# Moving the three-part split, the layer norm and three products to GpSimd and the evictions of q, k, v and y to ScalarE in an attention and experts kernel

### What does this kernel compute?

```python
xn = layernorm(x)
qkv = xn @ Wqkv + bqkv                         # q, k, v by heads of 8
q = q * cos + rotate_half(q) * sin             # sin and cos come from the same table
k = k * cos + rotate_half(k) * sin
probs = softmax(einsum('bhqd,bhkd->bhqk', q, k) / sqrt(8))
att = einsum('bhqk,bhkd->bhqd', probs, v).merge_heads() @ Wout + bout
logits = silu(xn @ router_w1) @ router_w2
weights, idx = top_k(softmax(logits.T), 32)    # for each expert, over the tokens
weights = weights / (weights.sum() + 1e-9)
xe = xn[idx]
y = ((silu(xe @ w1) * (xe @ w2)) @ w3) * weights
out = x + att + scatter_add(idx, y)
```

### What does the change do?

- Layer norm (subtract the mean, multiply by the reciprocal deviation) goes from VectorE to GpSimd. GpSimd no longer adds the output bias to x; x is copied from HBM to the output by one transfer, and the bias (with the bias of v multiplied by Wout) is added to the attention's output on GpSimd.
- q, k and v leave PSUM by ScalarE (q and k with their bias). GpSimd multiplies q and k by the table and makes all three parts (ten instructions for a row). Before, VectorE did the multiplication and the high part, ScalarE the middle part, GpSimd the two subtractions.
- The normalised attention (onorm) and the weighting of the experts' output (ys) are computed by GpSimd; the experts' output leaves PSUM by ScalarE in two halves, as two tasks.
- The product with v is two steps behind, with 12 instead of 8 buffers for the probabilities, and is issued after the second instead of the third pair of scores of a step.
- The four scatter additions of an expert no longer wait for one another; the loops of the first phase are unrolled; some tasks and transfers are issued in another order.

```diff
-TASK_AT = {1: "q", 2: "k", 3: "v", 4: "c0", 5: "xe", 6: "gate0", 7: "value0", 9: "o", 10: "gate1", 11: "value1",
-           12: "c1", 14: "y"}
+TASK_AT = {1: "q", 2: "k", 3: "v", 4: "c0", 5: "xe", 6: "gate0", 7: "value0", 9: "gate1", 10: "value1", 11: "o",
+           12: "c1", 13: "y0", 14: "y1"}
...
 @block.sync
-                sp.dma_start(out_rows[bass.ds(b * S, S), :].rearrange("(t p) d -> p t d", p=P), xb[:, par]
-                             ).then_inc(xb_out[par], DMA)
...
+            phase1(first_rows, 0)
+            phase1(first_rows, 4)
             store_parts(0)
+            sp.dma_start(out_rows, rows).then_inc(out_in, DMA)
             phase1(first_rows, 8)
...
 @block.tensor
-                        if j == 2 and step:
-                            times_v((step - 1) // 16, (step - 1) % 16 // 4, (step - 1) % 4)
+                        if j == 1 and step >= 2:
+                            times_v((step - 2) // 16, (step - 2) % 16 // 4, (step - 2) % 4)
...
 @block.scalar
-            def middle_part(b, n):
-                nc.scalar.copy(split[:, n, 1, :], rest[:, n]).then_inc(middle_done, 1)
+            def save_qk(no, b, n):
+                act.wait_ge(misc_done, no + 1)
+                after(act, split_step, SPLIT_STEPS * (b - 1) + n + 1)
+                nc.scalar.activation(raw[:, n], misc, ACT.Identity, bias=bqk[:, n:n + 1]).then_inc(misc_free, 1)
+
+            def save_v(no, b, par):
+                act.wait_ge(misc_done, no + 1)
+                after(act, pv_done, 16 * (b - 1))
+                nc.scalar.copy(v_ones[:, par, :, :, 0:HD], misc.rearrange("p (k h d) -> p k h d", k=KB, h=HEADS)
+                               ).then_inc(misc_free, 1)
...
+                elif name[0] == "y":
+                    act.wait_ge(misc_done, no + 1)
+                    after(act, ys_made, b)
+                    t = 2 * int(name[1])
+                    nc.scalar.copy(y_raw[:, t:t + 2, :].rearrange("p t d -> p (t d)"), misc[:, t * P:(t + 2) * P]
+                                   ).then_inc(misc_free, 1)
...
 @block.vector
-            def layer_norm(b, par, u):
-            def scale_and_rotate(no, b, n):
-                nc.vector.scalar_tensor_tensor(full[:, n], misc, bqk[:, n:n + 1], emb, ALU.add, ALU.mult
-                                               ).then_inc(misc_free, 1)
-                nc.vector.tensor_copy(split[:, n, 0, :], full[:, n]).then_inc(high_done, 1)
-            def save_v(no, b, par):
-            def normalise(b):
...
 @block.gpsimd
+            def layer_norm(b, par, u):
+                pool.wait_ge(rstd_made, b + 1)
...
+                for t in range(T):
+                    last = nc.gpsimd.tensor_scalar(xn[:, u, t, :], xt[:, u, t, :], mean[:, par, t:t + 1],
+                                                   rstd[:, par, t:t + 1], ALU.subtract, ALU.mult)
+                last.then_inc(xn_made, 1)
...
+            def split_qk(b, first=0, end=SPLIT_STEPS):
+                for at in range(first, end):
+                    k, n = divmod(at, 2)
+                    high, middle, low = (split[:, n, part, :] for part in range(3))
+                    if k == 0:
+                        pool.wait_ge(misc_free, qk_task(b, n) + 1)
+                    else:
+                        pool.wait_ge(split_step, SPLIT_STEPS * b + at - 1)
+                    if k == 0:
+                        op = nc.gpsimd.tensor_tensor(full[:, n], raw[:, n], emb, ALU.mult)
+                    elif k == 1:
+                        after(pool, split_out, 6 * DMA * b)
+                        op = nc.gpsimd.tensor_copy(high, full[:, n])
+                    elif k == 2:
+                        op = nc.gpsimd.tensor_tensor(rest[:, n], full[:, n], high, ALU.subtract)
+                    elif k == 3:
+                        op = nc.gpsimd.tensor_copy(middle, rest[:, n])
+                    else:
+                        op = nc.gpsimd.tensor_tensor(low, rest[:, n], middle, ALU.subtract)
+                    op.then_inc(split_step, 1)
...
             for b in range(B):
-                if b + 2 < B:
-                    four_subtractions(b + 2)
                 if b > 0:
-                    pool.wait_ge(misc_free, TASK_NO[b - 1, "y"] + 1)
                     add_expert(b - 1)
-                    pool.wait_ge(misc_free, TASK_NO[b, "o"] + 1)
-                    add_attention(b - 1)
                 if b + 1 < B:
                     if b > 0:
                         pool.wait_ge(misc_done, TASK_NO[b - 1, "xe"] + 1)
                     gather(b + 1)
+                if b + 2 < B:
+                    split_qk(b + 2)
+                if b > 0:
+                    normalise(b - 1)
+                    add_attention(b - 1, TASK_NO[b, "o"])
```

More of the change, by code:

```diff
@@ L59, in v_task, with qk_task @@
     return TASK_NO[(None, "v") if b == 0 else (b - 1, "v")]
+def qk_task(b, n):
+    return TASK_NO[(None, ("q", "k")[n] + "1" * b) if b < 2 else (b - 2, "qk"[n])]
 def head(g, j):
@@ L124, in attention_and_experts @@
         bqk = sb("bqk", [P, 2])
-        bv_all = sb("bv_all", [P, D])
+        bv = sb("bv", [P, 1])
+        bv_wide = sb("bv_wide", [P, P])
         bout_all = sb("bout_all", [P, D])
-        xb = sb("xb", [P, 2, T, D])
+        bout_bv = sb("bout_bv", [P, D])
         xT = sb("xT", [P, 4, S])
@@ L176, in attention_and_experts @@
         att = sb("att", [P, T, D])
+        att_sum = sb("att_sum", [P, T, D])
         w12 = sb("w12", [P, 2, 2, FF])
@@ L185, in attention_and_experts @@
         hT = sb("hT", [P, NF, S])
+        y_raw = sb("y_raw", [P, T, D])
         ys = sb("ys", [P, T, D])
@@ L249, in attention_and_experts @@
         th_made = sem("th_made")
+        ys_made = sem("ys_made")
+        att_summed = sem("att_summed")
         gathered = [sem("gathered0"), sem("gathered1")]
@@ L287, in attention_and_experts @@
         block = ctx.enter_context(nc.Block())
-        N_CONSTS, N_WEIGHTS = 4, 3
+        N_CONSTS, N_WEIGHTS = 4, 4
         @block.sync
@@ L563, in times_v @@
                     last = nc.tensor.matmul(psum[32 * j:32 * j + 32, PV, :], v_ones[:, b % 2, i, head(g, j)[2], :],
-                                            probsT[:, 4 * (i % 2) + j, :], start=(i == 0), stop=(i == KB - 1))
+                                            probsT[:, 4 * (step % 3) + j, :], start=(i == 0), stop=(i == KB - 1))
                 last.then_inc(pv_done, 1)
@@ L579, in first_rows @@
                     pe.wait_ge(weights_in, DMA * N_WEIGHTS)
-                    pe.wait_ge(wqk_made, 2)
+                    pe.wait_ge(wqk_made, 3)
                     for n in range(2):
-                        last = nc.tensor.matmul(misc[:, n:n + 1], bqk_row[0:1, n, :], one[0:1, 0:1], start=True,
-                                                stop=True)
-                    last.then_inc(misc_done, 1)
+                        nc.tensor.matmul(misc[:, n:n + 1], bqk_row[0:1, n, :], one[0:1, 0:1], start=True, stop=True)
+                    nc.tensor.matmul(misc[:, P:P + D], bv_wide[:], wo[:], start=True, stop=True
+                                     ).then_inc(misc_done, 1)
                     pe.wait_ge(xT_kept, 1)
@@ L593, in _ @@
             phase1(first_rows)
-            phase1(route_body, 4)
-            with pe.Fori(2, B // 4) as i:
+            for i in range(1, B // 4):
                 phase1(route_body, 4 * i)
@@ L639, in task @@
                                      ).then_inc(misc_done, 1)
-                elif name == "y":
+                elif name[0] == "y":
                     start_task(no)
-                    for t in range(T):
+                    for t in range(2 * int(name[1]), 2 * int(name[1]) + 2):
                         for f in range(NF):
@@ L683, in route_body @@
             def route_body(b, par, u):
-                if is_row(b, 5) or is_row(b, 6):
-                    middle_part(0, b - 5)
+                if is_row(b, 3):
+                    act.wait_ge(misc_free, 1)
+                    save_qk(1, 0, 0)
+                elif is_row(b, 4):
+                    save_qk(2, 0, 1)
+                elif is_row(b, 5):
+                    save_v(3, 0, 0)
                 act.wait_ge(xT_done, b + 1)
@@ L701, in _ @@
             phase1(route_body)
-            phase1(route_body, 4)
-            with act.Fori(2, B // 4) as i:
+            for i in range(1, B // 4):
                 phase1(route_body, 4 * i)
@@ L734, in save_oT, with save_att @@
                 nc.scalar.copy(oT[:, g % 2], psum[:, PV, :]).then_inc(oT_made, 1)
+            def save_att(no, b):
+                act.wait_ge(misc_done, no + 1)
+                after(act, att_summed, b)
+                nc.scalar.copy(att[:].rearrange("p t d -> p (t d)"), misc).then_inc(misc_free, 1)
             def task(b, s):
@@ L746, in task @@
                     nc.scalar.copy(xe[:], misc).then_inc(misc_free, 1)
+                elif name == "q":
+                    save_qk(no, b + 2, 0)
+                elif name == "k":
```

(96 more changed lines are left out.)

100 lines of the change are left out of this document (31 added, 69 removed).

### Where does the old version spend its time?

How to read it: one execution, slowest core, us unless ns; L and a number is a source line. 1 busy time by engine, 2 the same in 40 slices (tenths; PEclk the granted TensorE clock), 3 DMA queues, 4 the chain that set the end, 5 groups by cost and what they waited for, 6 DMA issues and landing times.

```text
span 994.9 us, 15074 instructions
## 1 busy us (share of the span) xinstructions
PE 847.4 (85%) x5032; PEld 253.3 (25%) x5032; DVE 833.2 (84%) x1568; ACT 656.5 (66%) x1274; POOL 303.4 (30%) x268
## 2 busy tenths in 40 slices
PE   5664849999999999999999999999999999999880
PEld 2211102222323232322222222222322232323220
DVE  6977788999888888888889898989898989898510
ACT  2233006777777777777777777777777777787870
POOL 4542105022423232332333232323332333232212
PEclk9888558999999999999999999999999999999995
DMA  6698512446363626363727273636454454622212
GB/s 198 180 298 217 155 36 86 74 109 103 111 112 87 132 66 149 64 159 57 164 49 172 36 169 53 163 59 144 79 138 85 108 102 105 104 54 38 41 21 45
DMA packets 108245, 107.53 MB, mean 108 GB/s; under 512 B 18685, under 2 KB 93054, under 8 KB 105086
## 3 DMA queue, kind: packets, MB, share of 16 engines
q1 hardware_dynamic: 87946, 93.47, 37.1%
q0 software_dynamic: 19712, 12.59, 10.6%
q10 hardware_dynamic: 512, 0.53, 0.3%
HBM read 54.11 MB, written 51.90 MB: 107 GB/s over the span
## 4 chain that ended last, share of the span: by engine, by line
DVE 41%; PE 38%; ACT 9%; issue 5%; DMA 4%; SPq 2%; POOL 0%; DVEq 0%; ACTq 0%; POOLq 0%
DVE mx L853 29%; PE psum L563 11%; PE psum L538 11%; ACT probsT L765 5%; PE psum L638 4%; PE psum L644 3%; DVE gated L974 2%; PE psum L516 2%; PE psum L571 2%; DVE hT L978 2%; ACT th L753 2%; DVE probsT L815 2%; PE psum L521 2%; PE psum L551 2%; DMA logits_dram<-lg 1%
## 5 line engine op out<-in xcount | busy, mean ns | idle before, releaser
L765 ACT ACTIVATE probsT<-psum 128x512 f32<-128x512 f32 x1024 | 564.6, 605 | 199.3 <-PE psum L551 195.8
L853 DVE TENSOR_REDUCE mx<-psum 128x1 f32<-128x512 f32 x1024 | 638.8, 679 | 63.5 <-PE psum L538 61.1
L538 PE MATMUL psum<-k_stack,q_stack 48*128 48x512 bf16 x1024 | 359.5, 396 | 53.4 <-DVE mx L853 35.2
L551 PE MATMUL psum<-q_stack,k_stack 50*128 50x512 bf16 x1024 | 344.3, 386 | 1.5 <-ACT probsT L765 1.3
L563 PE MATMUL psum<-probsT,v_ones 128*32 128x512 f32 x2048 | 273.6, 606 | 2.9 <-ACT probsT L765 0.7
L538 PEld LDWEIGHTS psum<-k_stack,q_stack 48*128 48x128 bf16 x1024 | 87.2, 93 | 471.8 <-DVE mx L853 447.7
L1058 POOL DMA_INDIRECT out_dram<-ys,idx_now x64 | 100.6, 1572 | 248.3 <-DMA out_dram<-ys,idx_now 226.3
L1035 POOL TENSOR_TENSOR rest<-full,split 128x512 f32<-128x512 f32 x32 | 36.9, 1154 | 210.1 <-DVE split L838 210.1
L551 PEld LDWEIGHTS psum<-q_stack,k_stack 50*128 50x128 bf16 x1024 | 85.1, 93 | 17.8 <-ACT probsT L765 16.3
L638 PE MATMUL psum<-xe,w 128*128 128x512 f32 x128 | 72.0, 645 | 6.0 <-DVE gated L974 6.0
L1052 POOL DMA_INDIRECT xg<-xn_rows,idx_now x64 | 63.6, 994 | 19.3 <-issue 14.6
(11 more groups left out here) (87 smaller groups left out, 499.5 us busy)
## 6 DMA issues: line engine op xcount, KB each, us to landing
stack_dram<-split SPq DMA_DIRECT2D x32, 384.0 KB
q_stack<-stack_dram SPq DMA_DIRECT2D x32, 384.0 KB, 6.8
k_stack<-stack_dram SPq DMA_DIRECT2D x32, 384.0 KB, 9.7
stack_dram<-split SPq DMA_DIRECT2D x32, 256.0 KB
o_dram<-oT SPq DMA_DIRECT2D x256, 18.0 KB
probsT<-in_L_attn_x_dram SPq DMA_DIRECT2D x16, 256.0 KB, 3.6
xn_rows<-probsT SPq DMA_DIRECT2D x16, 256.0 KB, 2.9
out_dram<-xb SPq DMA_DIRECT2D x16, 256.0 KB, 3.3
```

The costliest lines, as they stand in the source:

```text
L538: nc.tensor.matmul(psum[:, SM[n % 3], :], q_stack[rows, b % SLOTS, a, m * P:(m + 1) * P], k_stack[rows, b % SLOTS, a, :], start=True, stop ...
L551: nc.tensor.matmul(psum[:, ST[m % 3], :], k_stack[rows, b % SLOTS, a, i * P:(i + 1) * P], q_stack[rows, b % SLOTS, a, :], start=True, stop ...
L765: nc.scalar.activation(probsT[:, 4 * (s % 2) + j, :], psum[:, ST[m % 3], :], ACT.Exp, scale=SCALE).then_inc(exp_done, 1)
L853: nc.vector.tensor_reduce(mx[:, chunk % 2, at:at + 1], psum[:, SM[n % 3], :], AX_X, ALU.max).then_inc(max_done, 1)
```

### How long did it take before?

| what | before |
|---|---|
| time, median of 3 | 996.71 us (996.66 to 998.27) |
| the profiled execution: its time, its span | 996.78 us, 994.9 us |
| TensorE (PE) busy | 847.4 us (85%) |
| VectorE (DVE) busy | 833.2 us (84%) |
| ScalarE (ACT) busy | 656.5 us (66%) |
| GpSimd (POOL) busy | 303.4 us (30%) |
| chain that ended last | DVE 41%, PE 38%, ACT 9%, issue 5%, DMA 4% |

### Did it help?

Change in run time: -4.5%.

The changed kernel takes 952.24 us (median of 4, 950.75 to 954.89) against 997.32 us before: a ratio of 0.955, 95% interval 0.9526 to 0.9574. The profiled execution took 954.89 us, with a span of 953.1 us against 994.9.

What follows compares the result with a forecast made beforehand. VectorE was taken to set the main phase's end, with TensorE close behind. 996.7 us less 66 in the main phase plus 2 in the tail gave about 933 us, between 908 and 963.

Steps and rivals of the forecast that it cites:

- 66 us off the main phase: Main phase: a row falls from 52.0 to about 47.6 us, 4.4 less, over some 15 rows 66 us.
- a few us either way in the first phase: First phase: loses VectorE's layer norm and 16 stores, but transfers set its end; a few us either way.
- 2 us more at the end: Tail: GpSimd's slower normalising and the added bias cost about 2 us.
- VectorE's relief: Main phase: seven operations leave VectorE, 4.4 us a row, all on the chain of waits, leaving 42.6 us.
- the place: Main phase: earlier product with v spreads TensorE's two blocks more evenly, cutting some VectorE idle time; no size given.
- VectorE's idle time: Main phase: most of VectorE's 5 us of idle time a row stays; with 42.6 busy about 47.6 us.
- GpSimd and ScalarE: Main phase, per row: GpSimd gains some 11 us, staying near 28 of 52; ScalarE nets about 1.2 more, 40.6.
- The rival in which GpSimd's queue delays: GpSimd's queue delays each row 5 us, layer norm stretches first phase 10 us: about 1010 us; chance of slower 0.05.

### Why the time fell inside the forecast's range, and which steps missed

The forecast was 933 us with a range of 908 to 963: 66 us off the main phase, from 52.0 to 47.6 us a row, a few us either way in the first phase and 2 us more at the end. Measured are 952.24 us, 0.955 of before, and a row of 48.00 us instead of 51.62. So a gain of 64 us was told and 45 came: in the traces the main phase gave 52.0 us, the first phase cost 7.5 and the end 2.8.

**The main cause** of the gain is that two things together shortened a row of the main phase from 51.62 to 48.00 us. VectorE got rid of 3.3 us of busy time a row (46.5 to 43.2), and the product with v was moved between the scores, one step further behind, so that TensorE's two long blocks in a step (this product and a small task) lie further apart. With VectorE's load alone put back into the changed kernel (seven unused reduces a row) the row took 49.88 us, 1.88 more; with the product with v alone put back to its old place 49.42, 1.42 more; with both 51.33. So VectorE's relief is worth 1.88 us a row and the place 1.42, the two add up, and 0.29 is left for the rest of the change. That the place helps by its spacing, and not by the further step of lag that came with it, is read from TensorE's timelines and not shown by a run of its own.

**VectorE's relief was booked too high, twice.** The forecast took 4.4 us a row off VectorE, all of it on the chain of waits. The means of the removed instructions, 0.43 to 0.74 us, do add up to 4.4 us, but neighbouring instructions overlap (four of its reduces for the row maxima take 2.48 us in a row, where four means of 0.68 make 2.7), and VectorE's busy time fell by 3.3. And not all of it was on the chain: of 3.6 us of busy time put back, the row gave up only 1.88, as TensorE was close behind. The forecast's own rows showed that: TensorE was busy for 48.2 of the 52.0 us, more than the 47.6 that the row was to take. TensorE's busy time then shrank as well, from 47.8 to 46.2 us a row for the same number of matmuls, on which the forecast had not counted; a single score is recorded as 0.39 us of work, two in direct succession as 0.60 together.

**VectorE's idle time**, which was to stay near 5 us a row, did (5.1 before, 4.8 after), but for two reasons that cancel: with the product with v in its old place it was 6.5 us in the changed kernel, and the new place brought it down to 4.8. The forecast named the place as a help and gave it no term of its own; it measured 1.42 us a row in the changed kernel, and 0.84 where the kernel before had only this edit (984.9 us), a difference that stays open. So the row of 47.6 us came near 48.0 with some luck: VectorE's relief was booked 2.5 us too high, against which stood 1.4 for the place and 0.3 for the rest of the change, both booked at nothing, and a start of 52.0 us, the length of a chosen window, that was 0.4 above the real row.

**What bounds the row now.** In the step with a task that was followed, TensorE runs without a gap (3.17 us); in the one without behind it VectorE's four reduces set the pace (2.49 us). Half of the experts' last product left out, 0.9 us of TensorE's work a row, made the row only 0.45 us shorter, since VectorE and ScalarE's copy of the output then end last: TensorE's relief alone does not give its full length there.

**GpSimd and ScalarE** came out about as forecast: GpSimd at 24.4 us a row (28 were told; its casts took 0.60 us and its products up to 1.28, where at most 1.15 was told for each), ScalarE at 40.2 (40.6). The rival in which GpSimd's queue delays the split q and k or the normalised rows by 5 us in each row, and its layer norm stretches the first phase by 10, did not happen: in the main phase VectorE and TensorE wait for neither in the trace, and with the copy of x moved out of its middle the first phase ended 4.0 us earlier than before. One rule of the Trainium skill spoke against the change: "GPSIMD Engine Reference", section 3.1 (Elementwise), has tensor_tensor on GpSimd 1.96 times as long as on VectorE. This case's trace comes near it (the normalised attention, onorm, took 1.27 us against 0.68, a factor of 1.87), and the change won time all the same, because VectorE's time was scarce and GpSimd's was not.

**The first phase was the step with the wrong cause.** It was to end a few us earlier or later, its end set by transfers; it ended 4.6 to 7.5 us later in five traces. The new copy of x to the output, 4 MB in one transfer in the middle of the phase, took 17.8 us; the fourth transfer behind it in SyncE's queue, a store, took 8.00 us to issue, and GpSimd stood 9.06 us without a new row. With only the copy issued later the kernel took 942.5 us, and the main phase began at 145.5 us instead of 154.2 to 157.0 (149.5 before the change). The forecast counted the 16 stores that went and not the transfer that came. The end of the kernel cost 2.8 us more, 2 were forecast.

### What carries over to other kernels?

An engine's removed work is worth its length only until the next engine's order of work holds. Read how far behind that one is before booking the whole (here TensorE, 3.8 us idle in a row of 51.6), and look twice at a forecast that is shorter than another engine's busy time. Where an engine that works in order feeds short rings of buffers, the place of its long blocks can be worth nearly as much as removing work (here 1.42 us a row against 1.88). A large transfer should not go into a queue ahead of loads and stores that are needed soon (here it cost 8.6 to 11.5 us); sum the moved bytes by where they stand in the queue, not only in total.

### What was not expected of the hardware?

In the kernel before, VectorE's layer norm of a row (four instructions) took 1.11 us when GpSimd ran only the short reciprocal root beside it (at 78.28 us), but 3.01 us with GpSimd's operations on SBUF next to it. VectorE's timeline of the kernel before:

```profile
30.94 3.01 DVE L815 TENSOR_SCALAR probsT<-probsT,mean,rstd 128x128 f32<-128x128 f32 x4
```

and GpSimd's in the same stretch:

```profile
31.49 1.16 POOL L1035 TENSOR_TENSOR rest<-full,split 128x512 f32<-128x512 f32 x1
32.60 1.26 POOL L1028 TENSOR_TENSOR xb<-probsT,bout_all 128x512 f32<-128x512 f32 x1
```

The extra 1.9 us lie beside 2.4 us of GpSimd's work. The Trainium skill, "SBUF — State Buffer", section "Who interferes with whom", says that VectorE's tensor_scalar can need a pair of ports that it shares with GpSimd, and that whoever comes second is then blocked for the whole instruction; the 3.01 us fit this, though the trace does not show the ports themselves. The reduces from PSUM in the main phase show nothing of the kind: their mean is 679 ns before and 682 ns after, with GpSimd busy for 16.4 and 24.4 us a row. On GpSimd the same layer norm takes 3.12 us in the changed kernel, which makes a row of the first phase 4.2 us long with the reciprocal root.
